# A norm's root order on ScalarE and the place of one weight fold on TensorE and VectorE, in an eight-layer network on one core

### What is the reference?

```python
def _layernorm(x, axis=-1, eps=1e-05):
    m = jnp.mean(x, axis=axis, keepdims=True)
    v = jnp.var(x, axis=axis, keepdims=True)
    return (x - m) / jnp.sqrt(v + eps)
...
    def _L0_ffn_ref(x, gate_w, gate_b, weight1, weight2):
        logits = jnp.einsum('bsd,ed->bse', x, gate_w) + gate_b
        probs = jax.nn.softmax(logits, axis=1)
        vals, idx = jax.lax.top_k(probs.transpose(0, 2, 1), K)
...
        pooled = jnp.einsum('bked,bke->bed', gathered, topv)
...
    def _L2_ffn_ref(x, W, V, gamma, beta):
        Wx = jnp.einsum('bti,hi->bth', x, W)
        flat = Wx.reshape(B * T, H)
        mean = jnp.mean(flat, axis=0)
        var = jnp.var(flat, axis=0)
        Wx = ((flat - mean) * jax.lax.rsqrt(var + BN_EPS) * gamma + beta).reshape(B, T, H)
        def step(yt, wx_t):
            yt = jax.nn.sigmoid(wx_t + yt @ Vt)
            return (yt, yt)
...
    def _L3_ffn_ref(x, router_w, router_b, expert_w, expert_b):
        router_probs = jax.nn.softmax(x @ router_w + router_b, axis=-1)
...
        expert_out = jnp.einsum('bnd,edc->bnec', x, expert_w) + expert_b
```

### What does the change do?

Two edits that do not touch each other. In the norm ahead of the second recurrence, ScalarE's step for block u (its root, and the copy to `z_t` of block u-2) now stands ahead of the copy of block 4+u into `x_cols`, not behind it. The fold of the eighth layer's router and expert weights (`f3_weights_pe`, two products of 264 columns) moves on TensorE from ahead of the pooling's turns to behind its last product, and its two VectorE instructions (`f3_weights_dve`) move from between the copies of the second and the fourth group to behind the scaling of the pooled sums.

```diff
@@ def ln_act(act, L) @@
             for u in range(LN_STEPS):
+                ln_act_step(act, L, u)
                 if L is r2 and u < Q // 2:
                     rows_back_act(act, Q // 2 + u)
-                ln_act_step(act, L, u)
@@ def f0_pe(pe) @@
             pool_rows(SEGI // 4 - 1).then_inc(L.s["pool_ps"], 1)
+            f3_weights_pe(pe)
             pe.wait_ge(L.s["pl"], L.at["pl"] + 4)
@@ def f0_dve(dve) @@
                 .then_inc(L.s["plt"], 1)
+            f3_weights_dve(dve)
             dve.wait_ge(L.s["o_ps"], L.at["o_ps"] + 1)
@@ @@
         def later_weights_pe(pe):
             tri_weights_pe(pe, t3)
-            f3_weights_pe(pe)
 
         def later_weights_dve(dve):
             tri_weights2_dve(dve, t1)
             tri_weights2_dve(dve, t3)
-            f3_weights_dve(dve)
             rec_weights2_dve(dve, r1)
             rec_weights2_dve(dve, r2)
```

### Where does the old version spend its time?

How to read it: one execution, slowest core, us unless ns; L and a number is a source line. 1 busy time by engine, 2 the same in 40 slices (tenths; PEclk the granted TensorE clock), 3 DMA queues, 4 the chain that set the end, 5 groups by cost and what they waited for, 6 DMA issues and landing times.

```text
span 529.5 us, 8983 instructions
## 1 busy us (share of the span) xinstructions
PE 425.5 (80%) x3226; PEld 321.7 (61%) x3226; DVE 366.6 (69%) x1191; ACT 234.5 (44%) x577; POOL 227.2 (43%) x294
## 2 busy tenths in 40 slices
PE   2788866987698866998599968698589877869995
PEld 2455853566344853797399945598355866736664
DVE  4887688748798388637634467301979389998885
ACT  1397654621577456677400038476369553300000
POOL 2499178001477078000000035000349369268994
PEclk9999999778799899999779979799579978569999
DMA  9400000000000000000000000000000000001223
GB/s 170 84 2 1 1 1 0 1 3 0 1 2 1 0 2 1 1 2 1 2 0 1 1 3 0 1 2 1 0 2 2 1 0 1 2 0 20 41 45 56
DMA packets 34671, 6.05 MB, mean 11 GB/s; under 512 B 33713, under 2 KB 34369, under 8 KB 34626
## 3 DMA queue, kind: packets, MB, share of 16 engines
q1 hardware_dynamic: 34626, 5.46, 5.9%
HBM read 3.36 MB, written 2.10 MB: 10 GB/s over the span
## 4 chain that ended last, share of the span: by engine, by line
PE 48%; DVE 37%; ACT 5%; POOL 5%; issue 3%; DMA 1%; SPq 1%; DVEq 0%; POOLq 0%
PE psum L1594 7%; DVE ab L750 6%; PE psum L1167 5%; DVE moments L334 5%; PE psum L1166 5%; DVE ab L734 5%; PE psum L469 3%; PE psum L624 3%; PE psum L1767 3%; POOL z L394 2%; PE psum L594 2%; PE psum L635 2%; PE psum L1787 2%; POOL gate L812 2%; PE psum L1772 2%
## 5 line engine op out<-in xcount | busy, mean ns | idle before, releaser
L594 PE MATMUL psum<-wp_L,z_t 64*128 64x320 f32 x384 | 66.1, 473 | 3.4 <-ACT z_t L372 2.1
L334 DVE BATCH_NORM_STATS2 moments<-x_cols 128x6 f32<-128x64 f32 x448 | 61.8, 214 | 3.1 <-ACT x_cols L873 1.8
L469 PE MATMUL psum<-ident,z 128*128 128x128 f32 x224 | 43.4, 332 | 22.3 <-POOL z L394 19.4
L469 PEld LDWEIGHTS psum<-ident,z 128*128 128x128 f32 x224 | 31.2, 170 | 45.7 <-POOL z L394 33.1
L372 ACT ACTIVATE z_t<-psum 128x512 f32<-128x512 f32 x56 | 40.0, 720 | 31.1 <-PE psum L469 30.9
L594 PEld LDWEIGHTS psum<-wp_L,z_t 64*128 64x128 f32 x384 | 33.3, 192 | 31.0 <-issue 27.6
L389 POOL MEMSET z<- 128x16 f32 x32 | 4.0, 126 | 112.1 <-DVE z L320 111.7
L1302 ACT ACTIVATE ab<-psum,mv 128x128 f32<-128x128 f32 x108 | 39.7, 368 | 16.2 <-PE psum L1167 5.9
L1167 PE MATMUL psum<-ab,R_vt 128*128 128x128 f32 x216 | 45.7, 294 | 0.0
L812 POOL TENSOR_TENSOR gate<-gate,stats 128x512 f32<-128x512 f32 x24 | 25.2, 1050 | 44.2 <-DVE stats L775 43.9
L1166 PE MATMUL psum<-z_t,wbnt 128*128 128x128 f32 x216 | 43.3, 283 | 0.8 <-DVE wbnt L1364 0.8
(11 more groups left out here) (271 smaller groups left out, 905.3 us busy)
## 6 DMA issues: line engine op xcount, KB each, us to landing
x_cols<-in_x_dram SPq DMA_DIRECT2D x16, 128.0 KB, 2.8
out_dram<-x_rows SPq DMA_DIRECT2D x32, 64.0 KB, 1.9
par<-in_par_dram SPq DMA_DIRECT2D x1, 644.5 KB
w<-in_w_dram SPq DMA_DIRECT2D x4, 64.0 KB, 2.3
w<-in_w_dram SPq DMA_DIRECT2D x1, 256.0 KB, 2.5
mask<-in_mask_dram SPq DMA_DIRECT2D x1, 64.0 KB, 2.8
row<-in_row_dram SPq DMA_DIRECT2D x1, 3.3 KB
w_bias<-in_w_dram SPq DMA_DIRECT2D x1, 8.0 KB, 1.8
```

The lines of the kernel that those rows point to most:

```text
L334: m = dve.bn_stats(moments[:, q, k:k + 2, :].rearrange("p k m -> p (k m)"), X4[:, SQ * q + s, g:g + 2, :].rearrange("p g c -> p c g"))
L469: m = pe.transpose(bank(b % 2)[:, k * N:(k + 1) * N], block_of(Z)(4 * b + k), ident[:, :])
L594: m = pe.matmul(bank(slot_bank(s) + h, 2 * 5 * C), ZT[rows, s, :], wp[l][rows, :, :], start=True, stop=True)
```

### What were the times without the change?

| what | value |
|---|---|
| time, median of 3 runs | 531.96 us (531.54 to 533.02) |
| the profiled execution: its own time | 531.37 us |
| its span in the profile | 529.5 us |
| PE busy, share of the span | 425.5 us, 80% |
| DVE busy | 366.6 us, 69% |
| ACT busy | 234.5 us, 44% |
| POOL busy | 227.2 us, 43% |
| mean granted TensorE clock | 0.9 |

### Faster or slower?

The edit hardly moved the run time (-0.49%).

| | before | after |
|---|---|---|
| time, median of 18 runs each | 532.03 us (529.00 to 535.06) | 529.38 us (526.18 to 532.06) |
| ratio | | 0.9951, 95% interval 0.9932 to 0.9971 |
| span of the profiled execution | 529.5 us | 527.5 us |
| PE / DVE busy | 425.5 / 366.6 us | 424.8 / 366.6 us |
| mean granted TensorE clock | 0.900 | 0.898 |

The changed kernel is faster by 2.65 us at the median, 0.49%. Both engines do the same work as before; it stands elsewhere.

What follows compares the result with a forecast made beforehand. The prediction took TensorE to bound the start of the pooling's turns. It summed 0.95 us there and 0.55 us in the norm to 1.5 us, plus 0.4 us for the clock: from 531.96 to 530.1 us, range 528.0 to 532.0.

Steps and rivals of the forecast that it cites:

- The step that the first root stands behind a copy that it needn't wait for: Second norm: the root waits behind the fifth copy; ahead of it, it starts about 0.7 us earlier, 0.55 us left.
- The step that this gain reaches the end: Behind the second norm: not stated, but the norm's 0.55 us was counted in full in the sum of 1.5 us.
- The step that TensorE's fold holds the first turns: Pooling: the fold's two products delay the turns; without them turns begin about 1.45 us earlier, some 0.95 us kept.
- The step that the fold just fits into the idle time behind the pooling at the full clock: Behind the last pooling product: TensorE idles 1.21 us; the two products need half of 2.42 us at full clock.
- The step that the clock may hold up into the next products: Near the pooling's end: more TensorE work there may keep the clock up into the next products, 0.4 us on average.
- The strongest way to the other side: Before the first turn: new TensorE idle time delays the clock's rise, fold takes 2.42 us, kernel ends near 533.7 us.

### Why was the prediction right, and where a step of it was off?

The main cause first. The kernel became 2.65 us faster at the median (532.03 to 529.38, ratio 0.9951, 0.9932 to 0.9971), and 0.9952 in a second comparison. The cause that the times of single edits show is the root order: with it alone the ratio was 0.9971 (0.9946 to 0.9997), with the fold's move alone 0.9996 (0.9976 to 1.0017), though the two intervals overlap. The root order shortens the second norm, from the first copy into `x_cols` to the batch aggregate, by 0.7 us in every profiled execution: 18.57 to 18.62 us in the four traces that have it, undelayed, 19.31 to 19.47 in the six that lack it. All the rest is how the two edits meet the half-clock stretches of TensorE, and there the size differs from one execution to the next.

Averages over the few traces can be given stretch by stretch. For the fold they compare five traces with it moved and five with its products issued once in the old place; for the root order, four with and six without:

| stretch | without the edit | with it | difference |
|---|---|---|---|
| pooling, from VectorE's match-replace to the scaling of the pooled sums | 11.3 | 10.7 | -0.6 |
| from there to that layer's last small step | 6.1 | 5.5 | -0.6 |
| second norm | 19.35 | 18.60 | -0.75 |
| second recurrence, its 54 later sigmoids | 27.2 | 27.6 | +0.4 |
| last stage, first weighing to last addition | 57.1 | 56.5 | -0.6 |

Together these are -2.1 of the 2.65 us. The norm's share is shown, and so is that the recurrence gives 0.4 us of it back; the other shares are averages of few draws. Single traces read 15.8 to 19.2 us without the fold's move and 15.7 to 17.5 with it over the first two rows together.

**The forecast** was 530.1 us in a range of 528.0 to 532.0, with "faster by over 0.3%" as the likeliest outcome. The time fell into it. That the total came so close is in part luck: two effects that the prediction gave no price, the recurrence's +0.4 us and the last stage's -0.6 us, nearly cancel.

**The step that the first root stands behind a copy that it needn't wait for, and that the norm ends 0.55 us earlier with the root ahead of it.** Right, and a bit small. The first root came 0.86 us earlier against the first copy (3.05 us behind it, not 3.91). TensorE's turns back didn't block it, since it took up the first scaled block straight behind them at 318.83. Of the 0.86 us, 0.13 were lost on the way to the batch aggregate, within the 0.1 to 0.2 that was allowed for the copies that ScalarE must now fit in between, and 0.73 were left. With the root order alone the kernel took 530.24 us, where the kernel before took 531.35 in the same comparison (ratio 0.9971).

**The step that this gain reaches the end.** It was unsaid, and it is only partly true. The recurrence behind the norm runs its first rounds at half clock. The clock came back 27.8 to 28.1 us behind the norm's first copy in nine of eleven traces (27.3 in the other two), with the root order or without. A norm that ends sooner thus leaves more of the recurrence at half clock. In the first pair of traces the batch aggregate came 1.16 us earlier and the clock's return only 0.4 us (at about 341.8 instead of 342.2). All eleven traces fit one line: the recurrence's later half took 26.81 us where the clock came back 7.8 us behind the aggregate, 27.13 to 27.20 where it was 8.4 to 8.5, 27.30 to 27.31 at 8.7 to 8.8, and 27.57 to 27.66 at 9.3 to 9.5, which are the four traces with the root order. So 0.4 of the 0.75 us are given back there.

**The last stage, which no step of the prediction named.** It read 56.5 us in all four traces with the root order, and 56.5 three times and 57.5 to 57.8 three times without. The long form goes with a clock that comes back 10.6 to 11.2 us behind the first weighing, the short one with 4.4 to 4.9 us. Which of the two it is also goes, in all eleven traces, with the same distance as above: long where the clock had come back up to 8.5 us behind the norm's aggregate, short from 8.7 us on. With both edits and a delay of 0.5 us put behind the norm, that distance was 8.4 us, the recurrence's half 27.13 and the last stage 57.73. So a norm that ends sooner can spare the last stage 1.2 us by where it leaves the later work against the clock's changes. That split of 0.2 us was read off the traces afterwards and not tested by a run of its own; that the root order always lands on the good side is not shown.

**The step that TensorE's fold holds the first turns, which come 1.45 us earlier without it, of which 0.95 us are kept.** The mechanism was right: with the two products issued twice the stretch from the match-replace to the pooled sums grew from 11.55 to 12.30 us in the three traces of the kernel before to 14.08 us and the kernel took 533.73 us, ratio 1.0042 (1.0014 to 1.0070). The size was read from one trace and taken for all. The first pair of traces seems to fit it closely (11.55 to 10.62, -0.93, with the first turn 1.38 us earlier against the weights), but that is in part luck: in the second of them the clock came back 8.3 us behind the match-replace and not 9.1. Where it came back at 9.1 us with the fold moved, in the kernel with the delayed norm, the stretch was 10.95, and the gain is 0.60 us. Where the clock was full ahead of the fold for longer and came back at 7.2 to 7.3 us, the stretch was 10.23 with the fold in place and 10.18 without it: TensorE had finished the fold at 103.5, when VectorE's first weights were ready at 103.2. Where it was half from before the stage until over 10 us into it, the fold's move took 12.3 to 11.5. So the fold's price is 0.05 to 0.8 us in the pooling by the clock it meets. Moved alone, it gave 530.92 us, ratio 0.9996 (0.9976 to 1.0017), which neither shows nor rules out its average.

**The step that the fold just fits into the idle time behind the pooling at the full clock.** Right: it took 0.71 us a product there and TensorE began the next one at 113.14 without a gap, when VectorE's sums had come. That next product started 1.14 us behind the scaling of the pooled sums, and 1.13 us before. That VectorE's two instructions cost nothing in the new place is also seen, since they run at 113.66 to 114.44 while VectorE waits until 116.34. In all five traces with the fold moved it met the full clock there, once by 0.2 us only (a clock back at 112.2, the fold's start at 112.4); what it costs at half clock is not shown.

**The step that the clock may hold up into the next products, for 0.4 us.** No row was named for this term, and the first pair of traces doesn't show it: the clock fell at 116.5 to 116.9 us in both, and the layer's last small step came 5.34 and 5.35 us behind the pooled sums. On the average of the traces 0.6 us do come there, but by another way. The clock fell 15.9 us behind the match-replace both in the first trace of before and with the norm delayed; the pooled sums came 0.60 us sooner in the second, so more of the small products behind them ran at full clock, and the last small step came 5.12 us behind them instead of 5.34. Most of the average is the late draw in two traces of the kernel before, 6.9 us each.

**The strongest way to the other side** was a late rise of the clock through the new idle time, for a time near 533.7 us. With the fold moved alone one trace shows such a rise, with every turn at half clock and 17.5 us up to the last small step, against 15.7 to 16.1 in the other four traces with the fold moved. But the kernel before shows the same late rise in two of three traces, with no idle time ahead of the turns, and takes 19.1 us there. A late rise needs no idle time, and the moved fold makes that case better by 1.6 us.

Of TensorE's clock the Trainium skill says ("TensorE: Matmul & The Clock Gate", Part 1) that the same kernel runs a different number of its matmuls at the low clock from one execution to the next, since the clock's watch runs free of the kernel. The three traces of the kernel before agree that the share differs: the clock came back 9.1, 10.5 and 10.6 us behind the match-replace, and the same instructions up to the last small step took 16.89, 19.14 and 19.15 us. The page also advises not to fit to one count, as the penalty is under 1% of a typical span. The spread of 2.3 us between these traces is 0.4% of this kernel's span, and nearly the size of the change that was measured.

### What carries over to other kernels?

Before an engine's work is reordered for a gain under 1%, look at which clock the stretch ran, and ask what the gain would be at the other one: a product that blocks in one execution is hidden in another, where the work ahead of it ran at full clock. Ask also where the clock comes back in the stage behind: here a stage that ended 0.75 us sooner gave 0.4 us back to a recurrence that then ran longer at half clock. An instruction that waits in program order behind one it doesn't need (here a root behind a copy) was the gain that was the same in every trace. Moving work into another engine's wait cost nothing at its new place here, at full clock, and its gain at the old place is only as large as the last of the other waits allows. Judge such a change by stretches that are cut out of several traces of both kernels, compare traces in which the clock changed at the same point of the stage, and do not go by one pair of spans.

### What did the runs show of the hardware?

- The same kernel took 57.75 us in its last stage in one execution and 56.48 in two, with nothing else changed than where TensorE's clock came back from 1.2 to 2.4 GHz: at 478.7 us, 11 us behind the first weighing, or before 474, some 5 us behind it. VectorE, the bound of that stage, sat idle for 1.17 of the 1.27 us.
- In eleven traces the later half of the recurrence took 26.81 to 27.66 us, the longer the later the clock came back behind the batch aggregate (7.8 to 9.5 us). The last stage took its longer form in the four traces in which that was at most 8.5 us and its shorter one in the seven in which it was 8.7 us or more.
- Nothing was edited between the second layer and the second norm, yet that part took 199.1 us in one execution of the changed kernel, with the half clock from 250.7 to 271.2 us, and 195.5 in another, with the half clock from 261.1 to 267.9. Times of single executions ranged over 529.0 to 535.1 us for the kernel before and 526.2 to 532.1 for the changed one.
- Two fp32 products of 264 columns took 1.25 and 1.24 us at 1.2 GHz and 0.71 us each at 2.4 GHz behind the pooling: not quite half.
